# Attention operand stacks filled straight from SBUF, rows interleaved by product

### What is the reference?

```python
q = (x @ Wq.T).reshape(B, T, Hq, D).transpose(0, 2, 1, 3)      # 32 heads, D = 8
k = (x @ Wk.T).reshape(B, T, Hkv, D).transpose(0, 2, 1, 3)     # 8 heads
...
q = _apply_rope(q, cos, sin)
k = _apply_rope(k, cos, sin)
qg = q.reshape(B, Hkv, G, T, D)
att = jnp.einsum('bhgtd,bhsd->bhgts', qg, k) * scale
```

### What was edited?

The six products are listed by the q part and the k part that each takes, and stack row 6d+r now holds product r of element d. Product r is filled by one transfer for k (8 stack rows of 8 KB, every sixth, from 64 partitions of 1 KB) and one for q (8 stack rows of 16 KB from 64 partitions of 2 KB) straight from the parts' tiles: 24 transfers in place of 3 to DRAM and 12 back. The k parts are stored in the order high, middle, low. In the first iteration SP issues the even half and ACT the odd half; in the others SP issues all 24.

```diff
--- before.py
+++ after.py
@@ -50,8 +50,10 @@
 
 
 
-RUNS = ((0, 0, 3), (24, 1, 2), (40, 2, 1))
-ROWS = 6 * D
+Q_PARTS = (0, 0, 0, 1, 1, 2)
+K_PARTS = (0, 1, 2, 0, 1, 0)
+N_PROD = len(Q_PARTS)
+ROWS = N_PROD * D
 
 
 
@@ -351,6 +353,14 @@
                 sp.dma_start(d["acc"][i].rearrange("(k p) c -> p k c", p=P), repeated(x2[:, 2, :], TILES + 1)).then_inc(later, 16)
 
 
+        def load_stacks(queue, par):
+
+            top = 64 * par
+            for r in range(N_PROD):
+                rows = slice(top + r, top + ROWS, N_PROD)
+                queue.dma_start(kst[rows, par, :, :], kparts[:, K_PARTS[r], :]).then_inc(*stack_in.up(16))
+                queue.dma_start(qst[rows, :, :], qparts[top:top + 64, Q_PARTS[r]]).then_inc(*stack_in.up(16))
+
         A_link, B_link = sem("A_link"), sem("B_link")
         A_in = sem("A_in")
         A_again = sem("A_again")
@@ -365,7 +375,6 @@
         A_rest = sem("A_rest")
         A_cast = sem("A_cast")
         A_parts = sem("A_parts")
-        parts_out = sem("parts_out")
         stack_in = sem("stack_in")
         mx_mm, mx_rd = sem("mx_mm"), sem("mx_rd")
         nm_t, nm_s = sem("nm_t"), sem("nm_s")
@@ -527,20 +536,10 @@
                                 .then_inc(*rden_in.up(16))
                     if doP:
 
-                        sp.wait_ge(*A_parts.to(1))
-                        for par in range(2):
-                            sp.dma_start(d["qparts"][par].rearrange("s x n -> x s n"),
-                                         qparts[64 * par:64 * par + 64].rearrange("p s k t -> p s (k t)")).then_inc(*parts_out.up(16))
                         sp.wait_ge(*A_parts.to(2))
-                        sp.dma_start(d["kparts"].rearrange("s x t -> x s t"), kparts).then_inc(*parts_out.up(16))
-                        sp.wait_ge(*parts_out.to(16 * 3))
-                        for par in range(2):
-                            for row, part, n in RUNS:
-                                rows = slice(64 * par + row, 64 * par + row + D * n)
-                                src = d["kparts"][part:part + n].rearrange("s (d g) t -> (s d) (g t)", d=D)
-                                sp.dma_start(flat(kst[rows, par, :, :]), src).then_inc(*stack_in.up(16))
-                                src = d["qparts"][par, 0:n].rearrange("s (d j) n -> (s d) (j n)", d=D)
-                                sp.dma_start(flat(qst[rows, :, :]), src).then_inc(*stack_in.up(16))
+                        load_stacks(sp, 0)
+                        if project:
+                            load_stacks(sp, 1)
                         if project == 0:
                             load_later(sp)
                             sp.wait_ge(*ones_in.to(32))
@@ -904,7 +903,7 @@
                         transposed(F_T3, LN2W, LN2B)
                     if doP:
                         cast(1, qparts[:, 0], r1[:])
-                        cast(2, kparts[:, 2], kr1)
+                        cast(2, kparts[:, 0], kr1)
                         act.wait_ge(*A_mm.to(7))
                         if project == 0:
                             act.wait_ge(*vaug_set.to(1))
@@ -916,6 +915,9 @@
                         if doP and f in (1, 2):
                             cast(2 + f, (qparts[:, 1], kparts[:, 1])[f - 1], (r2[:], kr2)[f - 1])
                     if project == 0:
+                        act.wait_ge(*stacks_set.to(2))
+                        act.wait_ge(*A_parts.to(2))
+                        load_stacks(act, 1)
                         act.wait_ge(*w_in.to(16 * N_LOADS))
                         act.activation(decay[:], vecs[:, TDEC, :], ACT.Exp).then_inc(*exp_set.up(1))
                     if doB:
@@ -1064,13 +1066,13 @@
                         dve.tensor_tensor(r2[:], r1[:], qparts[:, 0], ALU.subtract).then_inc(*A_rest.up(1))
                         dve.wait_ge(*A_cast.to(2))
                         dve.wait_ge(*A_rest.to(2))
-                        dve.tensor_tensor(kr2, kr1, kparts[:, 2], ALU.subtract).then_inc(*A_rest.up(1))
+                        dve.tensor_tensor(kr2, kr1, kparts[:, 0], ALU.subtract).then_inc(*A_rest.up(1))
                         dve.wait_ge(*A_cast.to(3))
                         dve.wait_ge(*A_rest.to(3))
                         dve.tensor_tensor(qparts[:, 2], r2[:], qparts[:, 1], ALU.subtract).then_inc(*A_parts.up(1))
                         dve.wait_ge(*A_cast.to(4))
                         dve.wait_ge(*A_rest.to(4))
-                        dve.tensor_tensor(kparts[:, 0], kr2, kparts[:, 1], ALU.subtract).then_inc(*A_parts.up(1))
+                        dve.tensor_tensor(kparts[:, 2], kr2, kparts[:, 1], ALU.subtract).then_inc(*A_parts.up(1))
 
                     def invert_sums():
                         dve.wait_ge(*den_in.to(16 * HKV))
@@ -1605,7 +1607,6 @@
         return nc.dram_tensor(name, shape, dt).ap()
 
     d = {
-        "qparts": dram("qparts_d", [2, 3, C // 4, 2 * T], BF16), "kparts": dram("kparts_d", [3, HKV * D, T], BF16),
         "negmax": dram("negmax_d", [2, NT, HQ, P], BF16), "heads": dram("heads_d", [HKV, P, T]), "rden": dram("rden_d", [HQ, T]),
         "x6": dram("x6_d", [TILES, P, C]), "slots": dram("slots_d", [SLOTS, ROW]),
         "acc": [dram(f"acc{i}_d", [(TILES + 1) * P, C]) for i in range(NACC)],
```

### What did one profiled run look like?

One profiled execution on the slowest core, in us unless ns is written; L12 is line 12 of the kernel. 1 busy time (PEld: TensorE's weight loads), 2 busy tenths in 40 slices (PEclk: granted clock), 3 DMA queues, 4 the chain that ended last, 5 costly groups with the idle time before them and its releaser, 6 DMA issues. The chain is left out here.

```text
span 1234.1 us, 12256 instructions
## 1 busy us (share of the span) xinstructions
PE 825.1 (67%) x4314; PEld 466.8 (38%) x4364; DVE 692.8 (56%) x1392; ACT 365.5 (30%) x571; POOL 418.1 (34%) x507
## 2 busy tenths in 40 slices
PE   5055784498879878887997878769664439406920
PEld 2032332244434644543464344337323126204620
DVE  6069005287875478877647896653633861602426
ACT  2000751111772141078222206811320201203412
POOL 1000530010771215468131455713155103162743
PEclk9579997699989989999898999969887659658975
DMA  2899016300001721100153000010330000006976
GB/s 68 114 265 295 28 62 120 43 1 5 26 27 54 119 60 44 46 18 36 54 99 64 16 13 22 35 56 18 142 151 1 1 0 1 17 18 195 198 178 198
DMA packets 72614, 89.63 MB, mean 73 GB/s; under 512 B 15301, under 2 KB 58048, under 8 KB 71780
## 3 DMA queue, kind: packets, MB, share of 16 engines
q1 hardware_dynamic: 64360, 82.09, 25.4%
q0 software_dynamic: 8192, 6.74, 3.0%
HBM read 52.54 MB, written 46.85 MB: 81 GB/s over the span
## 5 line engine op out<-in xcount | busy, mean ns | idle before, releaser
L1084 DVE TENSOR_REDUCE negmax<-psum 128x2 f32<-128x256 f32 (+3 forms) x256 | 193.3, 814 | 69.5 <-PE psum L688 68.0
L953 POOL TENSOR_SCALAR_AFFINE_SELECT probs<-probs 128x256 f32<-128x256 f32 x256 | 144.6, 590 | 187.3 <-ACT probs L842 184.4
L842 ACT ACTIVATE probs<-psum 128x1024 f32<-128x1024 f32 x128 | 124.9, 1036 | 250.0 <-PE psum L699 249.4
L686 PE MATMUL psum<-kst,qst 128*128 128x128 bf16 (+3 forms) x489 | 114.2, 302 | 90.8 <-DMA qst<-qparts_d 65.7
L936 POOL TENSOR_TENSOR rsB<-veB,mhalf 128x4 f32<-128x4 f32 (+1 forms) x32 | 27.4, 855 | 248.5 <-DVE veB L448 248.5
L969 POOL DMA_INDIRECT slots_d<-routed,idx x96 | 93.9, 979 | 47.6 <-issue 27.7
L686 PEld LDWEIGHTS psum<-kst,qst 128*128 128x128 bf16 x512 | 50.4, 99 | 152.6 <-issue 84.3
L719 PE MATMUL psum<-probs,vaug 128*32 128x512 f32 (+3 forms) x1024 | 88.7, 492 | 27.9 <-POOL probs L953 18.4
L688 PE MATMUL psum<-causal,identb 128*128 128x128 bf16 x512 | 99.6, 222 | 1.5 <-issue 0.2
L699 PE MATMUL psum<-qst,kst 128*128 128x384 bf16 (+2 forms) x357 | 69.9, 322 | 26.8 <-ACT probs L842 15.5
L961 POOL TENSOR_TENSOR big<-big,z 128x512 f32<-128x512 f32 (+1 forms) x24 | 30.7, 1278 | 119.8 <-ACT z L828 80.9
(11 more groups left out here) (236 smaller groups left out, 1454.1 us busy)
## 6 DMA issues: line engine op xcount, KB each, us to landing
heads_d<-hout SPq DMA_DIRECT2D x32, 256.0 KB, 2.0
probs<-in_we SPq DMA_DIRECT2D x20, 384.0 KB, 6.5
acc_d<-x SPq DMA_DIRECT2D x3, 2176.0 KB, 16.7
probs<-acc_d SPq DMA_DIRECT2D x7, 512.0 KB, 8.7
slots_d<-x SPq DMA_DIRECT2D x1, 3468.0 KB, 17.1
big<-slots_d SPq DMA_DIRECT2D x32, 96.4 KB, 4.7
qparts_d<-probs SPq DMA_DIRECT2D x8, 384.0 KB, 4.5
qst<-qparts_d SPq DMA_DIRECT2D x8, 384.0 KB
```

The costliest lines, as they stand in the source:

```text
L686: pe.matmul(psum[:, to, 0:(i + 1) * P], qst[:, j, i * P:(i + 1) * P], kst[:, par, j // 2, 0:(i + 1) * P], start=True, stop=True)
L842: act.activation(probs[:, at + par, 0:OWN], pflat[:, 1024 * par:1024 * par + OWN], ACT.Exp, scale=SCALE).then_inc(*sc_exp.up(1))
L953: pool.affine_select(out=blocks, in_=blocks, compare_op=ALU.is_ge, fill=0.0, base=0, pattern=[[0, 2], [1, P]], channel_multiplier=-1).then ...
L1084: dve.tensor_reduce(negmax[:, i, 2 * j:2 * j + 2], psum[:, to:to + 2, 0:(i + 1) * P], AX.X, ALU.max, negate=True).then_inc(*mx_rd.up(1))
```

### What were the times without the change?

| what | value |
|---|---|
| median of 3 runs | 1234.91 us |
| the profiled execution's own time | 1235.85 us |
| its span | 1234.1 us |
| PE busy / DVE busy, share of the span | 67% / 56% |
| PE idle until `DMA qst<-qparts_d`, before L686 | 65.7 us in 2 waits |
| first score matmul after the stacks, batch 0 / 1 | 69.94 us / 231.84 us |
| the same for batch 2, no idle time before it | 445.55 us |
| the same for batch 3, no idle time before it | 667.29 us |
| part copies to DRAM start, batch 2 / 3 | 405.76 us / 627.37 us |
| last stack transfer issued, batch 0 / 1 / 2 | 43.51 / 206.37 / 415.90 us |
| maximum stage of batch 0 on DVE (L1084) | 70.56 us to about 118.2 us |

### What happened to the run time?

The edit saved 2.4% of the run time.

The changed kernel takes 1203.62 us (median of 4 runs, 1199.77 to 1204.31) against 1234.56 us for the kernel before on the same chip. The ratio is 0.9758, 95% interval 0.9728 to 0.9788. By this ratio the gain is 29.9 us of 1234.56 (26.2 to 33.6); the two medians lie 30.9 us apart.

A forecast was written before the change was run, and what follows sets the result against it. The prediction took transfers to bound the kernel where the change acts, with TensorE waiting for the stacks of batches 0 and 1. Its sum was 1234.9 - 22 (batch 0) - 15 (batch 1) = 1198 us, range 1188 to 1211.

The forecast's parts named there:

- TensorE waits for the stacks of batches 0 and 1: Before the first scores TensorE idles 39.85 and 25.85 us until the last stack transfer lands; batches 2 and 3 win nothing.
- Crowded targets: Stack fills: old transfers write 8 to 24 neighbouring partitions, taken as why DMA engines 0.92 busy move only 108 GB/s.
- A set takes about 12 us at 200 GB/s: Stack fills: 2.36 MB at 200 GB/s take about 12 us instead of some 27; 24 issues of some 0.4 us fit.
- The trip through DRAM: Between parts ready and stack transfers: the copy of the parts to DRAM falls away, 6 us.
- Batch 0 gains 22 us: First scores of batch 0: TensorE starts 22 to 24 us earlier, counted as 22 us because of the queue's backlog.
- The queue's backlog of weights and table fills: Maxima of batch 0 share this queue, busy until 118 us; it shrinks only by about 5 + 15 us plus a little.
- Batch 1 gains 15 us: First score of batch 1: stacks land at about 209 us, VectorE's norms end at 216.9, so 15 us are gained.
- The other side: Stack copies in 1,536 small pieces take 45 us a set, ending at 1263 us; chance of slower by over 0.2%: 0.05.

### Why was the prediction right, and where a size was off?

The main cause of the measured outcome: the stacks, the rows that each score matmul sums over, are now written by transfers that spread their 8 rows over 48 partitions (every sixth) instead of writing neighbouring ones. With only the row order put back to blocks the kernel took 1235.47 us, 1.0048 times the time of the kernel before on its chip, so the whole gain of 29.9 us hangs on the interleaved order. Copying straight from the tile adds to it: with the DRAM copy of the parts (the three bf16 pieces into which each q and k is split) put back and the order kept, the kernel took 1215.36 us (0.9868), so the trip is worth about 13.6 us (7 to 20). With the rows in blocks, the copy straight from the tile alone gained nothing.

The forecast was 1198 us, from 1188 to 1211; measured were 1203.62 us.

- *TensorE waits for the stacks of batches 0 and 1, and all gain lies there; batches 2 and 3 are hidden.* Right. Its idle time for the stacks fell from 65.7 to 36.4 us, 29.3 us, and the first scores of batches 2 and 3 still follow their predecessors without a gap.
- *Crowded targets are why the DMA engines were busy and slow.* Right, and shown by the run with blocks: the 2.36 MB of a set took 40.5 us instead of 23.2 in batch 1, and a piece of 2 KB 250 ns instead of 103 ns. What it is that neighbouring partitions share, no run here separates. The Trainium skill, page "SBUF — State Buffer", section "Door 1: The DMA port swizzle", maps four neighbouring partitions to one port of about 27 GB/s. As an estimate from that page, 8 neighbouring rows reach two ports, 54 GB/s; the trace agrees roughly, with 58 GB/s in batch 1 with blocks.
- *A set takes about 12 us at 200 GB/s, and its 24 issues of 0.4 us fit into that.* This is the term that was mis-sized. While stacks are filled, the changed kernel moves 179 GB/s in batch 0 and 140 in batch 1, with the DMA engines 0.53 and 0.52 busy. An issue takes 0.59 to 0.71 us in batch 1, so 24 of them last 15.7 us, longer than the whole set was given. From the parts to the first score it is 19.6 us in batch 0, and from the first transfer 23.2 in batch 1. The busy share means about half of the engines. The Trainium skill, page "DMA: Bandwidth & Descriptors", section "Why a DMA increments its semaphore by 16 and not by 1", says that a copy uses the largest number of engines up to 16 that divides both sides' slowest dimension. That is 8 for 8 rows from 64, and the trace agrees roughly (0.53 of 16 is 8.5).
- *The trip through DRAM is worth 6 us a batch.* About right: with it put back, the first score came 3.8 us later in batch 0 and 6.3 us later in batch 1.
- *Batch 0 gains 22 us.* It gained 16.7: the set was slower than assumed.
- *The queue's backlog of weights and table fills would limit batch 0.* It did not: the row maxima of the scores, which leave by the same queue, did so at 99.41 us, directly after VectorE's last operation on them ended at 99.38. But the DMA engines fell idle less than 1 us earlier, so how a quicker set would have fared is not shown.
- *Batch 1 gains 15 us because VectorE's norm becomes last.* It gained 12.7: the norm ends at 195.9 and the first score comes 2.3 us after it. One cause of that is that SP sends the whole even half first. With the halves in turn on one queue, the set of batch 1 took 20.2 us, and there the norm was the last to end, as forecast.
- *The other side, sets of 45 us from slow small pieces.* It did not happen, but with blocks the same small pieces took 37.5 and 40.5 us: it was the row order that kept it away, not the piece size.

The two measured terms, 16.7 + 12.7 = 29.4 us, give nearly the 29.9 us of the ratio.

### What carries over to other kernels?

When DMA engines show a high busy share at a low rate, look at which partitions each transfer writes, before the bytes, the source or the queue. Choose the row order of an operand that a matmul sums over so that each transfer spreads over many partitions; the sum does not care. Where transfers can be issued in any order, alternate between distant groups of partitions, and try that before a second issuing engine: with one queue and the halves in turn the set of batch 0 took 19.4 us, with two queues 19.6. And ask what waits next. A set that landed 3.8 us sooner moved the start of the maxima not at all, when VectorE's norm ended later.

### What did the runs show of the hardware?

- Spreading 8 target rows over 48 partitions cut the mean time of a 2 KB packet from 250 to 103 ns. Packets of 16 KB from DRAM fell from 2338 to 809 ns, where the number of transfers and of queues changed too.
- Mixing the two halves matters more than the second queue. With one queue and one half after the other, batch 0 took 25.2 us; in turn 19.4 us; with two queues 19.6 us. The Trainium skill, page "SBUF — State Buffer", section "Can I just issue two DMAs to hit both halves?", holds that two transfers at once, one to each half, serialize, with 6% gained; for these small transfers on half of the engines the measurement differs, 25.2 to 19.4 us, and decides.
- An issue of an 8-row transfer within SBUF took 0.60 us on SP almost throughout (0.28 to 0.42 us for the old q transfers of 8 to 24 rows from DRAM). When SP and ACT both issued such transfers it took 0.6 to 1.7 us, so 24 issues lasted 12.2 us instead of 15.6 on one queue. With rows of 16 KB from DRAM, both queues kept to about 0.7 us an issue, and the 24 lasted 9.5 us.
